# When TensorE learns which expert's weights a tile uses: 23 register loads moved ahead of the tiles

## The edit

The load of a register tile's expert number is taken out of its first layer. TensorE loads all 23 numbers into 23 registers: five after `tokens()`, four behind the first layer of tile 1, two behind each of tiles 2 and 3, one behind each of tiles 4 to 11, and two behind that of tile 12. So that `tile_i` is there in time, VectorE computes it (5 small operations) in the place of one 128x1280 weight part, `low(1, 1)`, which goes behind the operation that TensorE's `gate_sums` waits for. TensorE now waits for `tile_i` ahead of `gate_sums`. The matmuls, their order and their waits stay as they are; `second` is only rewritten as a loop over `second_step`, and the argument `beside` is never given.

```diff
+NUMBERS = (4, 2, 2, 1, 1, 1, 1, 1, 1, 1, 1, 2)
@@ first layer, TensorE
             if j == E:
-                pe.wait_ge(tile_known, 1)
                 pe.wait_ge(b1_ready, 1)
             if j == E + 1:
                 pe.wait_ge(b_evac, 4)
-            if j >= E:
-                expert[j] = pe.value_load(tile_i[0:1, j - E:j - E + 1], min_val=0, max_val=E - 1)
             pe.wait_ge(turned[j % XB], 16 * (j // XB) + 16)
@@ order, TensorE
         tokens()
+        def load_number(j):
+            expert[j] = pe.value_load(tile_i[0:1, j - E:j - E + 1], min_val=0, max_val=E - 1)
+
+        pe.wait_ge(tile_known, 1)
+        for j in range(E, E + 5):
+            load_number(j)
         gate_sums()
         first(0)
...
-        for j in range(1, SPARSE):
+        numbers = iter(range(E + 5, SPARSE))
+        for j in range(1, E + 1):
             first(j)
+            for _ in range(NUMBERS[j - 1]):
+                load_number(next(numbers))
             second(j - 1)
             if j in extras:
                 extras[j]()
+        for j in range(E + 1, SPARSE):
+            first(j)
+            second(j - 1)
@@ VectorE
         tt(best[:, :, 0:TOPK], ew[:], ...).then_inc(weight, 1)
-        low(dve, 1, 1)
+        tiles()
         dve.wait_ge(weight, 2)
...
         red(weigh[:], prod[:].rearrange("p k m e -> p m e k"), AX, ALU.add).then_inc(weighed, 1)
+        low(dve, 1, 1)
...
-        tiles()
+        shares_of()
```

More of the change, by code:

```diff
@@ L1631, in both_rows, with first @@
             return rows2[:, bass.ds(expert[j], 1), 1, at].rearrange("p e i -> p (e i)")
-        def first(j):
+        def first(j, beside=None):
             if j < E:
@@ L1660, in first @@
                         last = mm(both[:, 0:P], weights(j, 0, 1, at), x[:, a, 0], start=False, stop=(a == HT - 1))
-                last.then_inc(h_full, 1)
-        def second(j):
-            if j < E:
[L1665 to L1678, removed]
+                    if j >= E and i == len(ts) - 1:
+                        last.then_inc(h_full, 1)
@@ new lines, in first, with second_step @@
+                    if beside is not None:
+                        second_step(beside, t)
+                if j < E:
+                    last.then_inc(h_full, 1)
+        def second_step(j, t):
+            if t == 0:
+                if j < E:
+                    low_done(pe, j, 1)
+                if j >= 2:
+                    pe.wait_ge(o_evac, j - 1)
+            if t in (0, PARTS_B[0]):
+                pe.wait_ge(h_low, 2 * j + (1 if t == 0 else 2))
+            out = bank[:, O_BANKS[j % 2]]
+            at = slice(2 * t * H, 2 * (t + 1) * H)
+            hi, lo = (h16[:, j % 2, k, t * P:(t + 1) * P] for k in range(2))
+            if j < E:
+                mm(out[:, 0:H], hi, rows2[:, j, 1, at.start:at.start + H], start=(t == 0), stop=False)
+                mm(out[:, 0:H], hi, rows2[:, j, 1, at.start + H:at.stop], start=False, stop=False)
+                last = mm(out[:, 0:H], lo, rows2[:, j, 1, at.start:at.start + H], start=False, stop=(t == IT - 1))
+            else:
@@ L1679, in second @@
                 mm(out, hi, both_rows(j, at), start=(t == 0), stop=False)
                 last = mm(out[:, 0:H], lo, both_rows(j, slice(at.start, at.start + H)), start=False, stop=(t == IT - 1))
-            last.then_inc(o_full, 1)
+            if t == IT - 1:
+                last.then_inc(o_full, 1)
+        def second(j):
+            for t in range(IT):
+                second_step(j, t)
         def pool_rows(k):
@@ L1891, in vector, with tiles @@
         stt(out=sidx[:], in0=tokens, scalar=-1.0, in1=gsh[:], op0=ALU.add, op1=ALU.add).then_inc(slots, 1)
+        def tiles():
+            link(tt(extra[:], first_of[:], extra[:], ALU.add))
+            ends = prod[:].rearrange("p k m e -> p (k m e)")[:, 0:DYN * E].rearrange("p (j e) -> p j e", e=E)
+            link(tt(ends, extra[:].unsqueeze(1).broadcast_to([P, DYN, E]),
+                    index[:, IOTA][:, 0:DYN].unsqueeze(2).broadcast_to([P, DYN, E]), ALU.is_le))
+            link(red(tile_f[:], ends, AX, ALU.add))
+            link(ts(tile_f[:], tile_f[:], float(E - 1), None, ALU.min))
+            copy(tile_i[:], tile_f[:]).then_inc(tile_known, 1)
         dve.wait_ge(chance, 4)
@@ L1913, in vector, with shares_of @@
         ts(gsh[:, 0:E], share[:], 1.0 / SCALE, None, ALU.mult).then_inc(share_made, 1)
[L1914 to L1921, removed]
+        def shares_of():
+            dve.wait_ge(tile_known, 1)
             mine = pick[:].rearrange("p k m e -> p (k m e)")[:, 0:DYN * E].rearrange("p (j e) -> p j e", e=E)
```

## The computation

```python
E, K = (12, 3)                       # H = 256, I = 640, 1024 tokens in all
logits = jnp.einsum('bsh,he->bse', x, Wr) + br
probs = jax.nn.softmax(logits, axis=-1)
top_vals, top_idx = jax.lax.top_k(probs, K)
ew = jax.nn.softmax(top_vals, axis=-1)
out = jnp.zeros_like(x)
for e in range(E):
    sel = top_idx == e
    mask = sel.any(axis=-1)
    w_e = jnp.sum(jnp.where(sel, ew, 0.0)) / jnp.maximum(sel.sum(), 1)
    h = jax.nn.relu(jnp.einsum('bsh,hi->bsi', x, w1[e]) + b1[e])
    h = jnp.einsum('bsi,ih->bsh', h, w2[e]) + b2[e]
    out = out + mask[..., None] * (w_e * h)
```

## Baseline

| | us |
|---|---|
| median of 3 runs | 1317.52 (1315.61 to 1317.71) |
| the profiled execution: its own time | 1321.53 |
| its span | 1319.7 |
| PE (TensorE matmul) busy | 1215.6 (92%) |
| DVE (VectorE) busy | 1131.1 (86%) |
| ACT (ScalarE) busy | 974.7 (74%) |
| POOL (GpSimd) busy | 663.7 (50%) |

### One profiled run, no edit

How to read it: one execution, slowest core, us unless ns; L and a number is a source line. 1 busy time by engine, 2 the same in 40 slices (tenths; PEclk the granted TensorE clock), 3 DMA queues, 4 the chain that set the end, 5 groups by cost and what they waited for, 6 DMA issues and landing times.

```text
span 1319.7 us, 35596 instructions
## 1 busy us (share of the span) xinstructions
PE 1215.6 (92%) x13356; PEld 1015.2 (77%) x13356; DVE 1131.1 (86%) x2092; ACT 974.7 (74%) x2076; POOL 663.7 (50%) x566
## 2 busy tenths in 40 slices
PE   6679999999999999999999999999999974689983
PEld 3458797979898888888888888888878863676652
DVE  5578999999999999999999999999998859876664
ACT  4868788787878787878788888888877654775431
POOL 0543555454545555546464555554546312687640
PEclk8889999999999999999999999999999996799995
DMA  3000112120202020203030302020202158557643
GB/s 130 1 18 2 27 49 34 33 42 26 54 26 53 27 53 26 56 23 78 3 78 1 66 2 66 2 65 5 63 10 41 36 201 283 145 85 116 98 53 100
DMA packets 123893, 75.10 MB, mean 57 GB/s; under 512 B 93272, under 2 KB 116324, under 8 KB 122192
## 3 DMA queue, kind: packets, MB, share of 16 engines
q1 hardware_dynamic: 117008, 63.65, 19.0%
q0 software_dynamic: 6720, 9.18, 4.8%
HBM read 42.39 MB, written 9.04 MB: 39 GB/s over the span
## 4 chain that ended last, share of the span: by engine, by line
PE 80%; DVE 7%; issue 3%; DMA 3%; ACT 3%; POOL 2%; SPq 0%; POOLq 0%; DVEq 0%; ACTq 0%
PE bank L559 13%; PE bank L714 6%; PE bank L701 6%; PE bank L760 6%; PE bank L731 4%; PE bank L749 4%; PE bank L740 3%; PE bank L649 3%; PE bank L641 3%; PE bank L657 3%; PE bank L1659 2%; PE bank L609 2%; PE bank L610 2%; DVE con L1056 2%; PE bank L568 2%
## 5 line engine op out<-in xcount | busy, mean ns | idle before, releaser
L1056 DVE SCALAR_TENSOR_TENSOR con<-bank,taps,con 128x1022 f32<-128x1022 f32 (+2 forms) x192 | 245.2, 1277 | 22.1 <-ACT con L829 17.6
L559 PE MATMUL bank<-x,qkv 128*128 128x512 f16 x768 | 185.1, 393 | 6.9 <-DVE con L1056 6.9
L1214 POOL TENSOR_TENSOR gl<-const_sb,gc 128x512 f16<-128x512 f32 x128 | 130.0, 1042 | 120.1 <-DVE gc L1066 75.7
L559 PEld LDWEIGHTS bank<-x,qkv 128*128 128x128 f16 x768 | 73.6, 100 | 89.4 <-issue 9.3
L1249 POOL TENSOR_TENSOR oo<-oo 128x512 f16<-128x512 f32 x64 | 76.1, 1200 | 121.8 <-ACT oo L959 121.8
L1114 DVE TENSOR_TENSOR X<-X,bank 128x512 f16<-128x512 f16 x160 | 108.7, 680 | 17.2 <-PE bank L649 15.8
L898 ACT ACTIVATE Z<-bank 128x512 f16<-128x512 f32 x160 | 96.4, 604 | 23.7 <-PE bank L657 23.7
L1105 DVE TENSOR_TENSOR Y<-bank,ymask 128x512 f16<-128x512 f32 x160 | 109.1, 683 | 2.9 <-PE bank L641 2.3
L829 ACT ACTIVATE con<-bank,taps 128x512 f32<-128x512 f32 x128 | 85.4, 688 | 33.9 <-PE bank L559 33.8
L1241 POOL TENSOR_TENSOR kd<-k_tok,gc 128x512 f32<-128x512 f32 x48 | 50.1, 1045 | 111.6 <-PE bank L740 111.6
L760 PE MATMUL bank<-out,sqo 128*128 128x256 f16 x768 | 96.3, 277 | 9.3 <-DMA sqo<-oo 9.1
(11 more groups left out here) (293 smaller groups left out, 3928.5 us busy)
## 6 DMA issues: line engine op xcount, KB each, us to landing
wts<-in_w SPq DMA_DIRECT2D x9, 1280.0 KB, 8.3
w_qkv<-in_W_qkvz SPq DMA_DIRECT2D x16, 512.0 KB, 4.0
w_out<-in_W_out SPq DMA_DIRECT2D x16, 256.0 KB, 2.9
w_z<-in_W_qkvz SPq DMA_DIRECT2D x16, 256.0 KB, 2.8
sum_rows<-zero SPq DMA_DIRECT2D x6, 384.0 KB, 3.0
spare_w<-in_w SPq DMA_DIRECT2D x1, 1280.0 KB, 12.3
y_room<-in_w SPq DMA_DIRECT2D x1, 1280.0 KB, 14.0
room<-in_w SPq DMA_DIRECT2D x1, 1280.0 KB, 17.3
```

Source lines behind the costliest of these rows:

```text
L559: last = mm(bank[:, b], qkv16[:, w, a, t * P:(t + 1) * P], x16[:, x, a, b * S:(b + 1) * S], start=(a == k == 0), stop=(a == HT - 1 and k = ...
L1056: stt(out=out, in0=bank[:, 0:B, 0:S - k], scalar=taps[:, par, t, TAPS - 1 - k:TAPS - k], in1=out, op0=ALU.mult, op1=ALU.add).then_inc(tap_ ...
L1214: last = tt(gl[:, g % 2, k].rearrange("p (m r) d -> p m r d", m=2), upper.unsqueeze(1).unsqueeze(1).broadcast_to([P, 2, R, P]), gc[:, par, ...
```

## A guess before measuring

The prediction took TensorE's sequencer, not its array, to bound the register tiles. Removing 23 loads of 0.2 us gains 4.6 us, with no cost among the fixed tiles, giving 1313.0 us, range 1306.5 to 1317.5.

## Measured

The edit saved 1.1% of the run time.

| | before | changed |
|---|---|---|
| median, us | 1317.62 (1315.61 to 1319.65, 4 runs) | 1303.51 (1302.83 to 1303.80, 4 runs) |
| ratio, 95% interval | | 0.9888 (0.9871 to 0.9905) |
| span of the profiled execution, us | 1319.7 | 1302.0 |
| PE busy, us | 1215.6 | 1200.0 |

What follows compares the result with a forecast made beforehand.

Steps and rivals of the forecast that it cites:

- paces these tiles: Register tiles: TensorE's sequencer sets 4.14 us a tile; second layer and 20 first-layer matmuls need 3.3 us of array.
- gained in full: Register tiles: whatever leaves the sequencer's stream there shortens the time by as much, up to about 0.8 us a tile.
- VectorE's five operations: Among the fixed tiles: they replace a weight part of about their length, so gate sums should not be late; no cost.
- The way to the slower side: Load almost free in register tiles but stalling TensorE 0.2 us in 23 places before them: 1322 us; slower given 0.08.
- the price of a load: One register load in each register tile, taken as 0.2 us; 23 loads are 4.6 us.
- how soon the sequencer ran out of lead: Register tile: with second-layer matmuls issued every 0.125 us, the next first layer's seventh matmul leaves 0.1 us for load and waits.
- The second estimate: Behind the last fixed layer: 15 matmuls issued every 0.06 us leave 0.1 us for the load, every 0.04 us 0.4 us.

Runs made afterwards that it cites:

- short address: Weight addresses taken through a byte view, so their arithmetic has shorter rows: 1311.49 us made in the kernel before, 1301.27 us in the changed kernel.

## Looking back

### Why the prediction was wrong: one load weighs 0.65 to 0.85 us, not 0.2 us

**The main cause.** The change gains the time that the loads took in TensorE's stream in the register tiles. Before, a register tile took 4.13 us, and not because of the array: with constant addresses and no loads the same matmuls had a period of 3.28 us, and the kernel took 1299.1 us. Taking the one load out of each tile brought the period to 3.48 us; making it twice brought it to 4.98 us, and the kernel to 1337.0 us against 1318.95 us. So a load in each tile is worth 0.65 to 0.85 us. In a second pair of profiles the 22 periods of the register tiles add up to 88.57 us before and 74.45 us in the changed kernel: 14.1 us less, and 14.1 us is what the times differ by.

**What else moved.** The smaller effects nearly cancel. In that pair tile 0 began 2.65 us earlier in the changed kernel. The two loads behind tile 12's first layer lengthened that tile's way from its first matmul to its result by 1.3 us, and 1.2 us more were lost over the fixed tiles and at the end. VectorE's new order alone, with the loads put back at the heads, made the kernel 1.7 us faster (0.3 to 3.0 us). With the two loads moved up among the fixed tiles the kernel took 1304.0 us (1300.5 to 1304.4 us), so that their 1.3 us is on the path to the end is not shown by the times.

**What was right.** The prediction said that the sequencer, and not the array or another engine, paces these tiles, at 4.14 us against an array time of 3.3 us. That held. It said that whatever leaves the sequencer's stream there is gained in full, up to 0.8 us a tile. That held nearly: of a load's 0.85 us the period gave 0.66 us. It said that VectorE's five operations would make nothing late and the loads among the fixed tiles would cost nothing. In time that held within the scatter, but not in the trace: the gate sums came 6.95 us behind the last token matmuls instead of 4.88 us, because five loads of 0.7 us stood ahead of them. With the gate sums put ahead of the five loads the kernel took 1305.5 us, so this delay was no loss that can be seen; tile 0 waits for its gathered rows anyway. The way to the slower side had a load cost almost nothing in the register tiles and stall each place before them by 0.2 us. It did not come: from tile 0 to the first register tile both kernels take 50 to 51 us where GpSimd's transfers fall alike.

**The step that failed.** It is the price of a load, 0.2 us in the sum (23 loads, 4.6 us), which measured 0.65 to 0.85 us. The load has no row in PE's timeline, but it has three under its line: in the tile of the earlier trace rows TENSOR_LOAD of 0.30 us at 1263.4, FUSED_REGOPS of 0.15 us at 1263.8 and SEQ_ASSERT of 0.02 us at 1264.0 us, together more than 0.2 us. The price had instead been bounded by how soon the sequencer ran out of lead, that is, of matmuls handed out ahead of the array. Each of the second layer's ten matmuls was charged 0.125 us, the distance seen in the first layer, and 0.1 us was left for the load and the waits. That charge was carried from one kind of matmul to another. In the second layer two matmuls share a computed address, and they cost about half: with constant addresses in the second layers alone the period fell by 0.56 us, and not by the 0.95 us that 0.125 us each would have given. The same rows show the right sum once the load is made twice. There the first layer's seventh matmul starts 2.97 us behind the second layer's first (1247.48 to 1250.45 us); in the kernel before it starts 2.12 us behind it (1262.93 to 1265.05 us). The difference, 0.85 us, is one load. Of the 2.12 us, 0.85 us are the load and about 0.75 us the six distances in the first layer, so that only about 0.5 us are left for the ten matmuls of the second layer and the waits, where the prediction had put 1.25 us on the matmuls alone.

**The second estimate failed in the same way.** Behind the last fixed layer it allowed 0.06 us, and at the least 0.04 us, for each of 15 matmuls with constant addresses, and so found 0.1 to 0.4 us for the load. With constant addresses and four loads in each register tile the period was 3.91 us, which leaves 0.02 us for a plain matmul if a load takes 0.85 us, and 0.04 us if it takes 0.7 us. With 0.02 us the same rows give 1191.52 - 1.88 - 0.28 - 1188.67 = 0.7 us for the load (1188.67 and 1191.52 are the starts of the fixed layer's first matmul and of the next tile's 15th, 1.88 is 15 distances of 0.125, 0.28 is 14 of 0.02). The 0.06 us was close to the array's own distance between 128-column matmuls, 0.055 us, and by this estimate the sequencer was quicker than that; to bound the load from above, its lowest distance would have been needed.

**Where the cost of register addressing lies.** With one computed address used by all matmuls of a layer, the period was 3.29 us with the loads at the heads as before, and the kernel took 1300.6 us (one run, with other weights than the right ones). So the register operand costs nothing in itself; the arithmetic in front of the matmul does. An estimate from these runs: a plain matmul takes the sequencer 0.02 us; an address 0.105 us more (0.125 us between late matmuls less 0.02 us; the second layers' five addresses gave 0.56/5 = 0.11 us); a short address 0.095 us (0.115 us less 0.02 us); a load 0.85 us. A register tile has 30 matmuls and 25 addresses, which gives 4.1 us (measured 4.13 us). With short addresses and the load it gives 3.8 us (measured 3.84 us), with constant second layers 3.55 us (measured 3.57 us). The rows of an address are only 0.046 and 0.032 us long; what fills the rest of the 0.105 and 0.095 us was not tried.

**Why not more than 0.66 us.** Without its load the sequencer has about 3.2 us of work by this sum, a little less than the array, and yet the changed kernel took 3.48 us a tile. No other engine holds it there: with constant addresses the same waits let 3.28 us pass. The excess went with the short addresses, which brought the changed kernel to 3.29 us a tile and 1301.3 us. That a sequencer with so little to spare must first build up its lead in the second layer, and loses it again in the first, is the likely reason, but no run shows it.

### What to carry to other kernels

When matmuls of a steady loop start further apart than their columns need (0.125 us here, where 0.11 and 0.055 us were reached), and no wait is shown, price the sequencer's stream: count loads and address computations, not matmuls, and take each kind's price from a place where that kind stands alone. A bound from "how soon the lead ran out" needs the lowest price of the instructions that built the lead, since every overcharge there comes off the quantity sought. The cure can lie on either side: take the load out of the loop (14.1 us here), or give several matmuls one computed address, so that the load no longer counts (1300.6 us here in one run, with the load left in place and with the wrong weights; a version with the right ones was not tried).

### What the runs showed of the hardware that was not expected

- A register load from SBUF holds TensorE's instruction stream for 0.7 us (five in a row, 3.5 us) to 0.85 us (a tile's period with two loads instead of one, 4.98 against 4.13 us); about 0.16 us of it were the bounds check, by the period without it (3.97 us).
- The matmul behind the five loads started 2.0 us after its last operand was ready (1127.09 and 1129.07 us); put ahead of the loads it came 1.9 us sooner after the matmul before it. So the matmul was held back by the loads.
- Reading 23 numbers with one load instruction and moving them to 23 registers, with no bounds check, took only 0.5 us less than five single loads with theirs (from the last token matmuls to the gate sums 6.44 against 6.95 us). The one TENSOR_LOAD was 2.28 us long, the three FUSED_REGOPS behind it 0.09 to 0.19 us.
- Register arithmetic between matmuls: 0.125 us from matmul to matmul behind a FUSED_REGOPS row of 0.046 us, 0.115 us behind an ALU_OP row of 0.032 us, and the array's own 0.11 us (behind 256 columns) and 0.055 us (behind 128) with neither, the matmuls being register-addressed all the same.
- One and the same kernel took 54.2 and 50.5 us for its fixed tiles in two executions, as GpSimd's indirect transfers fell otherwise among them; the transfer that took 4.64 us in one took 1.65 us in the other.
